# Moving VectorE's additions, source listing, tile slots and finishing in a two-layer graph kernel

### What is the reference?

```python
def _rgcn_conv(x, W, Wroot, b, src, dst, etype):
    seg = dst * R + etype
    sums = segment_sum(x[src], seg, N * R)
    cnt = segment_sum(ones, seg, N * R)
    mean = (sums / maximum(cnt, 1)).reshape(N, R, -1)
    return x @ Wroot + b + einsum('nrd,rde->ne', mean, W)

# attention, 4 heads
x = h @ W; el = x @ Wl.T; er = x @ Wr.T
e = exp(leaky_relu(el[src] + er[dst], 0.2))
w = e / maximum(segment_sum(e, src, N), EPS)[src]
heads = [segment_sum(w[:, hd:hd+1] * x[dst], src, N) for hd in range(4)]
out = elu(stack(heads, axis=1) + b).reshape(N, 256)

h = relu(layernorm(x)); x = x + conv2(relu(conv1(h)))
h = relu(layernorm(x)); x = x + attention(h)
```

### What was edited?

In stages 1 and 2 the four additions of a group are no longer one run of work (`add_pairs`) but stand one by one between the other instructions of the step (`add_chunk`). The last but one tile's slot in `T1` goes from step 106 to 104, the last one's from 110 to 108. `finish_order` for the source order goes from step 105 of stage 2 to step 101 (`BLOCKS + 3`), and its scratch from `weight` to `tile_rel`. In stage 3 the slots of `T3` come one step earlier, and `finish` and `normalise` stand ahead of `scores`.

```diff
@@ -81,10 +81,9 @@
     DUE = [-(-((k + 1) * USED // TILES) // 4) for k in range(TILES)]
 
     DUE3 = [-(-((k + 1) * USED // LAST) // 4) for k in range(LAST)] + [-(-USED // 4)]
-
-    T1 = [d + 4 for d in DUE[:-2]] + [DUE[-1] + 2, DUE[-1] + 6]
+    T1 = [d + 4 for d in DUE]
     T2 = [d + 2 for d in DUE]
-    T3 = [d + 5 for d in DUE3]
+    T3 = [d + 4 for d in DUE3]
     assert all(b - a >= 4 for a, b in zip(T1, T1[1:])) and DUE[-1] <= GROUPS
 
     def tile_at(slots, s):
@@ -202,7 +201,7 @@
         weight = sb("weight", [P, CHUNKS], F32)
         slot_i = sb("slot_i", [P, CHUNKS], I32)
         slot2_i = sb("slot2_i", [P, CHUNKS], I32)
-        empty = weight
+        empty = tile_rel
 
         cols = sb("cols", [P, 8 * CHUNKS + 3 * 8 * P], F32)
         wide = cols[0:EP, 0:8 * CHUNKS].bitcast(F16).rearrange("p (s c) -> p s c", c=CHUNKS)
@@ -1032,13 +1031,14 @@
                 to = target[:, node_tile(tile, width)]
                 dve.tensor_tensor(to, source, to, ALU.add).then_inc(added, 1)
 
-            def add_pairs(g, o, done, added, target):
-                ids = tile_ids(DVE, o, g)
-                for h in range(2):
-                    p = 2 * g + h
+            def add_chunk(g, u, ids, done, added, target):
+
+                if not 0 <= g < GROUPS:
+                    return
+                p, v = 2 * g + u // 2, u % 2
+                if v == 0:
                     dve.wait_ge(done, p + 1)
-                    for v in range(2):
-                        add_sum(4 * g + 2 * h + v, ids[2 * h + v], sum_ps[p % 3][:, v * D:(v + 1) * D], added, target, D)
+                add_sum(4 * g + u, ids[u], sum_ps[p % 3][:, v * D:(v + 1) * D], added, target, D)
 
             def hot_group(g):
                 dve_in = loc16[:, 4 * g:4 * g + 4].unsqueeze(1).broadcast_to([P, P, 4])
@@ -1069,26 +1069,33 @@
             assert 3 + TILES < COUNT_AT and PLACE_AT + 2 * TILES + 1 < GROUPS
 
             for s in range(T1[LAST] + 2 + YC):
+                g = s - 4
+                ids = tile_ids(DVE, by_dst, g) if 0 <= g < GROUPS else None
+                add_chunk(g, 0, ids, summed1, added1, acc)
                 if s < GROUPS:
                     at_least(dve, hot_w, s - 3)
                     hot_group(s).then_inc(hot_ready, 1)
+                add_chunk(g, 1, ids, summed1, added1, acc)
+                b = s - 2
+                if 0 <= b < GROUPS:
+                    dve.wait_ge(looked, b + 1)
+                    at_least(dve, picked, b)
+                    shape = [P, 4, 3, R]
+                    dve.tensor_tensor(picks[:, :, :].rearrange("p u (a r) -> p u a r", r=R),
+                                      look_ps[:, 0:4 * PIECES].rearrange("p (u a r) -> p u a r", a=3, r=R),
+                                      relation[:, 4 * b:4 * b + 4, :].unsqueeze(2).broadcast_to(shape),
+                                      ALU.mult).then_inc(multiplied, 1)
+                add_chunk(g, 2, ids, summed1, added1, acc)
+                if 0 <= b < GROUPS:
+                    dve.wait_ge(multiplied, b + 1)
+                    dve.tensor_reduce(weight[:, 4 * b:4 * b + 4], picks[:, :, :], AX.X, ALU.add).then_inc(picked, 1)
+                add_chunk(g, 3, ids, summed1, added1, acc)
                 if s % 4 == 1 and 4 * s + 28 < CHUNKS:
                     relations(4 * s + 28, min(4 * s + 44, CHUNKS))
                 if s % 4 == 3 and s // 4 < TILES:
                     at_least(dve, root_out, TILES + sum(t + 1 + YC < s for t in T1))
                     at_tile = xb[:, s // 4 * D:(s // 4 + 1) * D]
                     dve.tensor_tensor(at_tile, at_tile, bias2[:, :], ALU.add).then_inc(biased, 1)
-                g = s - 2
-                if 0 <= g < GROUPS:
-                    dve.wait_ge(looked, g + 1)
-                    at_least(dve, picked, g)
-                    shape = [P, 4, 3, R]
-                    dve.tensor_tensor(picks[:, :, :].rearrange("p u (a r) -> p u a r", r=R),
-                                      look_ps[:, 0:4 * PIECES].rearrange("p (u a r) -> p u a r", a=3, r=R),
-                                      relation[:, 4 * g:4 * g + 4, :].unsqueeze(2).broadcast_to(shape),
-                                      ALU.mult).then_inc(multiplied, 1)
-                    dve.wait_ge(multiplied, g + 1)
-                    dve.tensor_reduce(weight[:, 4 * g:4 * g + 4], picks[:, :, :], AX.X, ALU.add).then_inc(picked, 1)
                 k = tile_at(T1, s - 1 - YC)
                 if k is not None:
                     t = ranked_tile(DVE, by_dst, k)
@@ -1096,9 +1103,6 @@
                     dve.wait_ge(biased, min((s + 1) // 4, TILES))
                     at_tile = xb[:, node_tile(t)]
                     dve.tensor_tensor(at_tile, y_ps[2][:, 0:D], at_tile, ALU.add).then_inc(root_out, 1)
-                g = s - 4
-                if 0 <= g < GROUPS:
-                    add_pairs(g, by_dst, summed1, added1, acc)
                 k = tile_at(T1, s + 1)
                 if k is not None:
                     t = ranked_tile(DVE, by_dst, k)
@@ -1112,17 +1116,19 @@
             dve.wait_ge(root_out, 2 * TILES)
 
             for s in range(T2[LAST] + 2):
-                if s < GROUPS:
-                    at_least(dve, summed2, 2 * (s - 3))
-                    for u in range(4):
+                g = s - 2
+                ids = tile_ids(DVE, by_dst, g) if 0 <= g < GROUPS else None
+                for u in range(4):
+                    add_chunk(g, u, ids, summed2, added2, xb)
+                    if s < GROUPS:
                         c = 4 * s + u
+                        if u == 0:
+                            at_least(dve, summed2, 2 * (s - 3))
                         last = dve.tensor_scalar(hot[:, ring_slot(s, u), :], iota16[:, 0:P], by_dst.loc[:, c:c + 1],
                                                  weight[:, c:c + 1], ALU.is_equal, ALU.mult)
-                    last.then_inc(hot2, 1)
-                g = s - 2
-                if 0 <= g < GROUPS:
-                    add_pairs(g, by_dst, summed2, added2, xb)
-                if s == GROUPS + 1:
+                        if u == 3:
+                            last.then_inc(hot2, 1)
+                if s == BLOCKS + 3:
                     finish_order(by_src, 1)
                 k = tile_at(T2, s - 1)
                 if k is not None:
@@ -1211,13 +1217,14 @@
                     if 0 <= g < GROUPS:
                         dve.wait_ge(summed3, 4 * g + u + 1)
                         add_sum(4 * g + u, ids[u], bank[u][:, 0:AW], added3, acc, AW)
-                g = s - 2
-                if 0 <= g < GROUPS:
-                    scores(g)
                 for k in [k for k in range(TILES) if T3[k] == s - 1]:
                     finish(k)
                 for k in [k for k in range(TILES) if T3[k] == s]:
                     normalise(k)
+
+                g = s - 2
+                if 0 <= g < GROUPS:
+                    scores(g)
 
 
 # ---- launch: one core; inputs and outputs as the reference has them ----
```

### Where does the old version spend its time?

How to read it: one execution, slowest core, us unless ns; L and a number is a source line. 1 busy time by engine, 2 the same in 40 slices (tenths; PEclk the granted TensorE clock), 3 DMA queues, 4 the chain that set the end, 5 groups by cost and what they waited for, 6 DMA issues and landing times.

```text
span 1990.8 us, 30729 instructions
## 1 busy us (share of the span) xinstructions
PE 1658.9 (83%) x7445; PEld 1062.4 (53%) x7445; DVE 1511.3 (76%) x4773; ACT 846.9 (43%) x2284; POOL 1394.3 (70%) x1440
## 2 busy tenths in 40 slices
PE   7999997788989889897777777777678888888886
PEld 3456554555555555554444444444366666665664
DVE  8899866666577777647888888888557777777776
ACT  3422574444534444434555555555123223323322
POOL 0177776777777777746777777777577777777774
PEclk9999999899989999999999999999768777778877
DMA  6322112455555555543333333333211111111111
GB/s 215 132 81 91 65 49 92 118 150 152 161 141 153 148 156 155 150 136 103 105 107 107 105 108 105 107 106 106 77 28 37 33 34 37 35 33 34 37 34 26
DMA packets 105223, 191.50 MB, mean 96 GB/s; under 512 B 34498, under 2 KB 46124, under 8 KB 105052
## 3 DMA queue, kind: packets, MB, share of 16 engines
q0 software_dynamic: 59200, 123.93, 24.5%
q1 hardware_dynamic: 45852, 65.61, 9.3%
HBM read 132.63 MB, written 56.81 MB: 95 GB/s over the span
## 4 chain that ended last, share of the span: by engine, by line
POOL 39%; PE 18%; issue 17%; DVE 14%; DMA 11%; DVEq 2%; ACT 1%; POOLq 0%; SPq 0%; ACTq 0%
POOL rows L397 15%; POOL cols L397 14%; POOL slots L384 9%; DMA rows<-y_rows,dst_idx 8%; PE bank L520 8%; DVE acc L1033 4%; PE bank L429 3%; DMA cols<-attention_rows,src_idx 2%; DVE lists L878 2%; PE turn L446 2%; PE turn L448 2%; DVE lists L882 1%; PE bank L623 1%; DVE cols L1171 1%; PE turn L423 1%
## 5 line engine op out<-in xcount | busy, mean ns | idle before, releaser
L397 POOL DMA_INDIRECT rows<-y_rows,dst_idx x832 | 804.9, 967 | 281.6 <-issue 224.5
L520 PE MATMUL bank<-rows,hot 128*128 128x256 f32 x1664 | 497.2, 413 | 185.6 <-DMA rows<-y_rows,dst_idx 123.0
L397 POOL DMA_INDIRECT cols<-attention_rows,src_idx x416 | 398.2, 957 | 143.1 <-issue 119.5
L520 PEld LDWEIGHTS bank<-rows,hot 128*128 128x128 f32 x1664 | 284.8, 194 | 390.1 <-DMA rows<-y_rows,dst_idx 124.4
L1033 DVE TENSOR_TENSOR acc<-bank,acc 128x256 f32 (+1 forms) x832 | 352.7, 424 | 87.0 <-issue 31.6
L623 PE MATMUL bank<-cols,hot 128*128 128x260 f32 x832 | 319.9, 523 | 81.8 <-DVE acc L1033 81.5
L429 PE MATMUL bank<-w_sb,hT 128*128 128x512 f32 x700 | 333.8, 607 | 2.5 <-ACT ystage L678 1.9
L384 POOL DMA_INDIRECT slots<-scatter_list x184 | 188.5, 1025 | 143.9 <-DVE scatter_list L905 85.2
L623 PEld LDWEIGHTS bank<-cols,hot 128*128 128x128 f32 x832 | 188.4, 251 | 171.1 <-issue 117.6
L1033 DVE TENSOR_TENSOR xb<-bank,xb 128x256 f32 x416 | 175.7, 422 | 70.3 <-PE bank L520 21.6
L648 ACT ACTIVATE cols<-cols,src_hi 128x128 f16<-128x128 f16 x392 | 145.4, 561 | 159.1 <-DVE cols L915 159.0
(11 more groups left out here) (193 smaller groups left out, 2013.0 us busy)
## 6 DMA issues: line engine op xcount, KB each, us to landing
y_rows<-ystage SPq DMA_DIRECT2D x200, 256.0 KB, 2.5
rows<-y_rows,dst_idx POOLq DMA_INDIRECT x832, 2.8
cols<-attention_rows,src_idx POOLq DMA_INDIRECT x416, 2.4
w_sb<-in_L_gnn_W SPq DMA_DIRECT2D x16, 256.0 KB, 4.8
out<-rows SPq DMA_DIRECT2D x24, 128.0 KB
slots<-scatter_list POOLq DMA_INDIRECT x184
xb<-in_x SPq DMA_DIRECT2D x1, 1280.0 KB, 9.6
xb<-in_x SPq DMA_DIRECT2D x1, 1152.0 KB
```

The lines of the kernel that those rows point to most:

```text
L397: pool.indirect_dma_start(out=ring[:, s, :], out_offset=None, in_=table, in_offset=bass.IndirectOffsetOnAxis(ap=o.idx[:, c:c + 1], axis=0) ...
L520: last = pe.matmul(sum_ps[p % 3][:, v * D:(v + 1) * D], hot[:, s, :], rows[:, s, :], start=True, stop=True)
```

### What were the times without the change?

| | us |
|---|---|
| median of 3 runs | 1993.79 (1991.37 to 1996.05) |
| profiled execution, its own time | 1992.63 |
| its span | 1990.8 |
| PE busy | 1658.9 (83%) |
| DVE (VectorE) busy | 1511.3 (76%) |
| POOL (GpSimd) busy | 1394.3 (70%) |
| ACT (ScalarE) busy | 846.9 (43%) |

### What happened to the run time?

The kernel needs nearly the same time, 0.25% less.

The changed kernel takes 1987.86 us (1984.37 to 1989.82, 11 runs) against 1993.36 us of the kernel before, measured beside it (11 runs): a ratio of 0.9975, 95% interval 0.9966 to 0.9984, or 5.5 us less (3.2 to 6.8). It is faster by 0.25%, inside the forecast range, with about 60% of the forecast 9.1 us. The profiled execution took 1988.03 us, its span is 1986.2 us.

A forecast was written before the change was run, and what follows sets the result against it. GpSimd's gathers were taken to set the pace, so only stretches without gathers count: 2.7 + 5.2 + 1.2 = 9.1 us, from 1993.8 to about 1984.7 us, range 1979.5 to 1990.0 us; faster by over 0.2%: 0.83.

The forecast's parts named there:

- GpSimd's gathers set the pace in all three stages: All three gather stages: one gather follows the other with a gap of about 0.3 us that waits for nothing.
- First handover: Between stages 1 and 2: tile 23's transpose, copy and first piece run while the last rows are under way; 2.7 us off.
- Second handover: Between stages 2 and 3: source listing at step 101 runs under the gathers, not ahead of the last tile's statistics; 5.2 us off.
- End: After the last gathers: normalisation runs before the last row lands; the exponential, hidden until now, takes part back; 1.2 us off.
- Spreading the additions is worth nothing: Stages 1 and 2: additions between other VectorE work shorten waits that nobody pays for; given 0 us.
- The way to a slower kernel that was named: Stage 3: scores behind normalising delay weighting, 1.3 us for each of 25 tiles, adding 33 us, about 2018 us; slower: 0.05.

### Why was the prediction right, and what it missed?

The kernel became faster because work left the stretches in which no gather runs, the handovers between stages and the end; that is the main cause, and it was forecast. With the moves alone (slots, listing, finishing), and the additions together as before, the kernel took 1984.3 us against 1992.6 us, 8.4 us less. The spreading of the additions took 3.6 us of that away again: with everything the kernel takes 1987.9 us. (Each compared with the kernel before measured beside it, 8.4 us and 5.5 us were gained, so 2.9 us were lost.) The forecast time lies only 3.2 us lower because two misses partly cancel: the stretches without gathers became 10.5 us shorter and not 9.1 us, and the gather stages, for which nothing was forecast, 4.5 us longer.

- **GpSimd's gathers set the pace in all three stages, one behind the other.** Right: in the trace of the changed kernel, too, no gap between gathers inside a stage is longer than 0.3 us.
- **First handover, 2.7 us off by the slot two steps earlier.** Right: 23.6 us became 20.8 us, and 21.7 us where the moves were made alone. The transpose and the first piece of tile 23, the last but one, are no longer in the chain.
- **Second handover, 5.2 us off by listing under the gathers.** Right, and the largest part: 16.6 us became 11.7 us; with the listing moved alone the kernel took 1988.2 us against 1992.6 us, and stage 2's gathers did not get longer (524.4 us, 524.8 us before). Of the forecast 5.2 us, 0.3 us did not come: tile 23's table, which ScalarE serves ahead of the last tile's square root, now stands in the chain. In the trace of the kernel with two of VectorE's comparisons exchanged (see the spreading) it does not, and this handover took 11.0 us.
- **End, 1.2 us off by normalising earlier.** Right: from the landing of the last row to its weighting it took 2.38 us before (2.38 us, too, with the spreading alone) and 0.95 us after (1.15 us with the moves alone), so 1.2 to 1.4 us are gone. The whole stretch from the last gather's start to the end became 2.8 us shorter, 23.4 us and then 20.6 us; in that the landing is 0.8 us quicker (3.21 us, 2.41 us), the last matmuls of the chain are 1.6 us shorter (6.21 us for 16, 4.62 us for 14) and what follows them is 1.0 us longer (10.7 us, 11.7 us). With the moves alone these matmuls took 6.37 us, so their 1.6 us cannot be put down to the move.
- **Spreading the additions is worth nothing.** Wrong, and this is the term that was mis-sized: it costs about 3 us in the changed kernel (3.6 us by the medians, 2.9 us by the gains), and with the spreading alone the kernel became slower, 1997.8 us against 1992.6 us. The step that failed was to take VectorE's work under the gathers as free because no gather waits for it. The spreading does shorten TensorE's waits for additions in stage 1, from 41.6 to 7.4 us, and nobody needed that. But it also shifts when VectorE's other work runs, against the beat of the gathers of 1.25 us. In stage 2 VectorE also prepares the listing of the edges by source, with one lane comparison (0.42 us, two inputs in SBUF) and four column comparisons (0.25 us each, one input) in a step. With the additions spread, the lane comparison ran over the point 0.18 us behind a gather's start in 40 of 416 gathers instead of 23, and 34 of those gathers took over 1.0 us instead of 12; a gather that nothing holds up takes 0.95 us. With that comparison put behind the column comparisons, the same work in another order, three gathers met it, stage 2's gathers were 2.1 us shorter and the kernel took 1985.3 us, 2.6 us less. This shows the cause for stage 2, which is some 2 us of the loss.
- **Left open.** Stage 1's gathers took 532.2 us in the changed kernel and 530.2 us with the moves alone, but 528.3 us with the spreading alone and 532.1 us with the listing moved alone and no spreading: the traces do not show that the spreading costs time there. Stage 3's gathers took 525.8 us instead of 523.7 us in the changed kernel, and also 525.7 us with the spreading alone, where stage 3's instructions are those of before; the traces say that more long gathers fell on weighting and finishing there (34 before, 54 and 52), but not what shifted them. The first gather started 1.4 us later than before, though nothing was changed ahead of it; with four other kernels that are the same up to there it was 0.3 to 0.8 us later, so this may be no more than what executions differ by.
- **The way to a slower kernel that was named**, finishing ahead of scores holding up the gathers for 33 us, did not come about: there was no such wait over 0.3 us.

The Trainium skill, in "SBUF — State Buffer", section "SBUF: two separate sides", says that VectorE and GpSimd share one port pair, which a VectorE instruction in a fast two-port mode, or with two inputs in SBUF against a GpSimd instruction that reads SBUF, holds to its end while the other stands still. The traces agree: additions with one input in PSUM held up 2 of 467 gathers whose start they covered in the changed kernel, the lane comparison 34 of 40, and in the kernel before a gather on the 1.07 us scan took 1.60 us. Of the 63 gathers that met a column comparison, with one input in SBUF, 17 were long too, by 0.1 us on average; whether these comparisons run in a two-port mode, no trace shows. The same section says that GpSimd cannot write the descriptors of a DMA issued from it while VectorE runs an instruction in a two-port mode; here what is seen is longer gather instructions on GpSimd, 29.1 us in all above 0.945 us each in 1248 gathers.

### What carries over to other kernels?

Where one engine issues gathers back to back, look for gains in the stretches where it does not issue: take work of other engines out of the handovers, and read what is really in the chain there. Reordering another engine's work inside such a stage is not free even where nobody waits for it: look at the length of the issuing instructions, not only at the gaps between them, and at what runs when one starts. Idle time of an engine is no room by itself: check what the engine in front of the gathers waits for before adding to it.

### What did the runs show of the hardware?

- A gather on GpSimd has one short sensitive stretch, about 0.1 to 0.2 us behind its start: in the changed kernel 149 of the 168 gathers over 1.0 us have a VectorE instruction with two inputs in SBUF running at 0.15 us (97 of the 1080 others), and 36 at 0.40 us. What a gather loses is about what is left of that instruction: 0.65 us on the 1.07 us scan.
- Two kernels differed only in the kind of two instructions of about 0.4 us that were added to each step. With one input in SBUF (statistics) they held up none of the 47 gathers of stage 3 whose start they covered, with two (a comparison) 30 of 46. Where two VectorE instructions overlapped, the older one was counted.
- VectorE at 68% busy in stage 1 of the kernel before (360.4 of 532 us) had less room than that says: 0.8 us more in a step of 5.1 us cost 32 us up to the next stage's first gather.
